# First attention of a fused four-layer kernel: exponentials by head on ScalarE, a minimum as bias, scores issued one sample ahead

**Trace summary.** How to read it: one execution, slowest core, us unless ns; L and a number is a source line. 1 busy time by engine, 2 the same in 40 slices (tenths; PEclk the granted TensorE clock), 3 DMA queues, 4 the chain that set the end, 5 groups by cost and what they waited for, 6 DMA issues and landing times. The chain is left out here.

```text
span 1210.6 us, 21455 instructions
## 1 busy us (share of the span) xinstructions
PE 915.9 (76%) x7784; PEld 763.3 (63%) x7784; DVE 681.3 (56%) x1560; ACT 454.3 (38%) x847; POOL 415.9 (34%) x395
## 2 busy tenths in 40 slices
PE   0793388888875433999927999999999999907776
PEld 0452277677764332888716999898998999803343
DVE  3409588999874620212224566666666665537865
ACT  0223245455542251111113445445454554317621
POOL 2008444444432464700024344353444432110024
PEclk9976689999985555999965999999999999957767
DMA  9300000000004213545200000000000000000002
GB/s 186 106 1 0 1 2 2 0 0 0 0 1 148 84 38 104 188 153 176 89 19 10 1 11 4 7 10 0 8 0 8 5 1 1 1 0 1 1 24 51
DMA packets 33076, 43.54 MB, mean 36 GB/s; under 512 B 8944, under 2 KB 27394, under 8 KB 33028
## 3 DMA queue, kind: packets, MB, share of 16 engines
q1 hardware_dynamic: 23536, 33.67, 9.4%
q0 software_dynamic: 8256, 8.34, 2.7%
q10 hardware_dynamic: 1236, 0.91, 0.3%
HBM read 34.21 MB, written 9.04 MB: 36 GB/s over the span
## 5 line engine op out<-in xcount | busy, mean ns | idle before, releaser
L1556 DVE TENSOR_TENSOR ta_o_lo<-ps,ta_o_hi 128x552 fp32r<-128x552 f32 x128 | 93.7, 732 | 138.6 <-ACT ta_o_hi L1418 138.6
L1418 ACT ACTIVATE ta_o_hi<-ps 128x552 fp32r<-128x552 f32 x128 | 81.4, 636 | 211.3 <-PE ps L1347 211.3
L1364 PE MATMUL ps<-ta_o_hi,tied_w_hi 128*128 128x276 f32 x512 | 155.1, 303 | 0.4 <-DVE ta_o_lo L1556 0.4
L1366 PE MATMUL ps<-ta_o_hi,tied_w_lo 128*128 128x276 f32 x512 | 148.4, 290 | 0.0
L1365 PE MATMUL ps<-ta_o_lo,tied_w_hi 128*128 128x276 f32 x512 | 148.4, 290 | 0.0
L1682 POOL TENSOR_TENSOR ta_e<-ta_e,ta_rc 69x552 f32<-69x552 f32 x64 | 71.0, 1109 | 157.0 <-DVE ta_rc L1544 156.8
L706 POOL TENSOR_TENSOR at_e<-at_e,at_rc 69x552 f32<-69x552 f32 x64 | 69.5, 1106 | 96.3 <-DVE at_rc L656 96.3
L1364 PEld LDWEIGHTS ps<-ta_o_hi,tied_w_hi 128*128 128x128 f32 x512 | 96.8, 189 | 6.6 <-issue 6.1
L1365 PEld LDWEIGHTS ps<-ta_o_lo,tied_w_hi 128*128 128x128 f32 x512 | 97.1, 190 | 0.0
L1366 PEld LDWEIGHTS ps<-ta_o_hi,tied_w_lo 128*128 128x128 f32 x512 | 96.8, 189 | 0.0
L1345 PE MATMUL ps<-ta_at_hi,ta_xhi 69*128 69x276 f32 x256 | 78.3, 306 | 6.7 <-DVE ta_at_lo L1549 3.8
(11 more groups left out here) (248 smaller groups left out, 2178.5 us busy)
## 6 DMA issues: line engine op xcount, KB each, us to landing
w<-in_L_ffn_W SPq DMA_DIRECT2D x16, 1024.0 KB, 8.0
ex_tied_w<-in_L_attn_weight POOLq DMA_DIRECT2D x4, 1024.0 KB, 9.3
img_hi<-in_x SPq DMA_DIRECT2D x4, 576.0 KB, 11.7
expert_rows<-zero SPq DMA_DIRECT2D x4, 552.0 KB
ex_x<-expert_rows SPq DMA_DIRECT2D x8, 276.0 KB
expert_outputs<-ex_y SPq DMA_DIRECT2D x8, 276.0 KB
img_lo<-in_x SPq DMA_DIRECT2D x2, 576.0 KB, 18.4
out<-H SPq DMA_DIRECT2D x8, 144.0 KB
```

The lines of the kernel that those rows point to most:

```text
L1364: pe.matmul(o, w_hi, o_hi, start=(g == 0 and t == 0), stop=False)
L1366: x = pe.matmul(o, w_lo, o_hi, start=False, stop=(g == 3 and t == 7))
L1418: return act.activation(dst, src, ACT.Copy)
L1556: dve.tensor_tensor(r(ol), vb[:, :, 0:CW].rearrange("p j (h t) -> p j h t", h=4), r(oh), ALU.subtract).then_inc(s_ol, 1)
```

**Timings so far.**

| what | value |
|---|---|
| time, median of 3 (lowest to highest) | 1213.49 us (1211.51 to 1216.58) |
| the profiled execution: time, span | 1212.33 us, 1210.6 us |
| PE, DVE, ACT, POOL busy over the span | 76%, 56%, 38%, 34% |
| busy in the 100 us from 200 to 300: PE, DVE, ACT, POOL | 86.70, 91.22, 52.24, 42.73 us |
| TensorE clock granted in that stretch | 1.00 of full |
| one subtraction of the maximum on DVE (L645), 69x552 | 729 ns |
| one exponential on ACT (L574), 69x552, from SBUF to SBUF | 656 ns (mean) |

**Reference program.**

```python
h = h + _L0_attn_ref(_layernorm(h, axis=-1), L0_attn_w_qkv, L0_attn_w_proj, L0_attn_b_proj)

def _L0_attn_ref(x, w_qkv, w_proj, b_proj):     # x: 32 x 69 x 256, 16 heads of 16
    SCALE = HEAD_DIM ** (-0.5)                  # 1/4
    qkv = jnp.einsum('bnc,cd->bnd', x, w_qkv)
    ...
    attn = jnp.einsum('bhqd,bhkd->bhqk', q, k) * SCALE
    attn = jax.nn.softmax(attn, axis=-1)
    out = jnp.einsum('bhqk,bhkd->bhqd', attn, v)
    out = out.transpose(0, 2, 1, 3).reshape(B, N, C)
    return jnp.einsum('bnc,cd->bnd', out, w_proj) + b_proj
```

**Patch.** The queries are copied out of PSUM with a factor of -1/4, so the scores in PSUM are -S/4. DVE takes only the minimum of each head's row, and no longer subtracts. ACT takes exp(-x + minimum) straight from PSUM with the minimum as its bias; as a bias is one number for each partition, this is one instruction for each head, of 69 columns, so eight for a unit where there was one. A unit is now two banks of the scores (`a`) and no longer half of the columns of all four banks; the order of the heads in `oT` and in the value tiles is changed to fit. The scores of a sample stand right behind the first turn of the sample before, and wait for the exponentials of that sample (`s_exp`) where they waited for the subtraction. On ACT each unit's exponentials stand by themselves between the copies.

```diff
@@ scores, on PE
-                    pe.wait_ge(s_sub, n)
+                    pe.wait_ge(s_exp, n)
...
@@ weigh, on PE
-                                          k.vp[q][:, j, 8 * m + 4 * c + r, :],
+                                          k.vp[q][:, j, 8 * c + 4 * m + r, :],
...
@@ pair, on PE
                 turn(i, q, 0, 0)
+                scores(i, q, 1)
                 if prev:
                     project(bi, bq, use(i, q, PROJ))
-                drained(pe, FIRST[V, 0] if isinstance(i, int) and (i, q) == (0, 0) else use(bi, bq, V))
                 turn(i, q, 0, 1)
                 if nxt:
                     values(nq, use(i, q, V))
+                drained(pe, FIRST[V, 0] if isinstance(i, int) and (i, q) == (0, 0) else use(bi, bq, V))
                 weigh(i, q, 0)
-                if nxt:
-                    scores(ni, nq, 0)
                 if prev:
                     back(bq, use(i, q, PROJ), use(i, q, BACK))
                 turn(i, q, 1, 0)
+                if nxt:
+                    drained(pe, FIRST[Q, 1] if isinstance(i, int) and (i, q) == (0, 0) else use(bi, bq, Q))
+                    scores(ni, nq, 0)
                 if two_on:
                     turn_tokens(i + 1, q, use(i, q, HT))
                 turn(i, q, 1, 1)
...
                 weigh(i, q, 1)
-                if nxt:
-                    drained(pe, FIRST[Q, 1] if isinstance(i, int) and (i, q) == (0, 0) else use(bi, bq, Q))
-                    scores(ni, nq, 1)
                 if two_on:
                     heads_of(q, K, use(i, q, K))
...
@@ exps, on ACT
-            def exps(i, q, j):
-                for m in range(2):
-                    e = eb[2 * j + m]
-                    act.wait_ge(s_sub, unit(i, q, 2 * j + m) + 1)
-                    act.activation(e[:], e[:], ACT.Exp, scale=HD ** -0.5).then_inc(s_exp, 1)
+            def exps(i, q, j, a):
+                u = 2 * j + a
+                act.wait_ge(s_mx, unit(i, q, u) + 1)
+                for c in range(2):
+                    for h in range(4):
+                        g, o = h // 2, 2 * c + h % 2
+                        x = act.activation(eb[u][:, NT * (4 * c + h):NT * (4 * c + h) + NT],
+                                           sc[0:NT, 2 * a + g, NT * o:NT * o + NT], ACT.Exp, scale=-1.0,
+                                           bias=mx[u][:, 4 * g + o:4 * g + o + 1])
+                x.then_inc(s_exp, 1)
...
@@ pair, on ACT
                 turned(i, q, 0, 0)
+                exps(i, q, 1, 0)
                 turned(i, q, 0, 1)
-                exps(i, q, 1)
                 if prev:
                     with_bias(pT[bq], use(i, q, PROJ))
+                exps(i, q, 1, 1)
                 out_heads(i, q, 0)
                 turned(i, q, 1, 0)
+                if nxt:
+                    exps(ni, nq, 0, 0)
                 if two_on:
                     to_sb(hT[q], use(i, q, HT))
                 turned(i, q, 1, 1)
                 if nxt:
-                    exps(ni, nq, 0)
+                    exps(ni, nq, 0, 1)
                 out_heads(i, q, 1)
                 if two_on:
-                    to_sb(qT[q], use(i, q, Q))
+                    to_sb(qT[q], use(i, q, Q), NEG)
                     to_sb(kT[q], use(i, q, K))
...
@@ less_max becomes least, on DVE
-            def less_max(i, q, j):
...
-                    dve.tensor_reduce(x, s, X, ALU.max).then_inc(s_mx, 1)
-                    dve.wait_ge(s_mx, n + 1)
-                    e = eb[u][:].rearrange("p (r e t) -> p r e t", r=4, e=2)
-                    dve.tensor_tensor(e, s, x.unsqueeze(3).broadcast_to([NT, 4, 2, NT]),
-                                      ALU.subtract).then_inc(s_sub, 1)
+            def least(i, q, j):
+                dve.wait_ge(s_S, sample(i, q, j) + 1)
+                for a in range(2):
+                    dve.tensor_reduce(mx[2 * j + a][:].rearrange("p (r h) -> p r h", r=2),
+                                      sc[0:NT, 2 * a:2 * a + 2, :].rearrange("p r (h t) -> p r h t", h=4),
+                                      X, ALU.min).then_inc(s_mx, 1)
...
@@ pair, on DVE
-                less_max(i, q, 1)
+                least(i, q, 1)
                 if two_on:
                     ln_stats(i + 1, q)
-                sums(i, q, 1)
+                sums(i, q, 1, 0)
+                if two_on:
+                    ln_apply(i + 1, q)
                 if nxt:
                     v_pad(nq, use(i, q, V))
-                if two_on:
-                    ln_apply(i + 1, q)
+                sums(i, q, 1, 1)
+                if nxt:
+                    least(ni, nq, 0)
                 if prev:
                     add_proj(bi, bq, use(i, q, BACK))
                 if nxt:
-                    less_max(ni, nq, 0)
-                    sums(ni, nq, 0)
+                    for a in range(2):
+                        sums(ni, nq, 0, a)
```

More of the change, by code:

```diff
@@ L364, in attention @@
         s_kd = sem("s_at_kd")
-        s_S, s_mx, s_sub, s_exp, s_sum, s_rc, s_nrm = (
-            sem(f"s_at_{n}") for n in ("scores", "max", "sub", "exp", "sum", "recip", "norm"))
+        s_S, s_mx, s_exp, s_sum, s_rc, s_nrm = (
+            sem(f"s_at_{n}") for n in ("scores", "least", "exp", "sum", "recip", "norm"))
         s_T, s_te, s_PV, s_xa = (sem(f"s_at_{n}") for n in ("turned", "turned_sb", "pv", "out_sb"))
@@ L372, in attention @@
         LAST = PAIRS - 1
+        NEG = -HD ** -0.5
         HT, Q, K, V, PROJ, BACK = range(6)
@@ L548, in _ @@
                     scores(0, 0, 0)
-            scores(0, 0, 1)
             all_pairs(pe, pair)
@@ L558, in copy, with to_sb @@
                 return act.activation(dst, src, ACT.Copy)
-            def to_sb(dst, u):
+            def to_sb(dst, u, scale=1.0):
                 b = filled(act, u)
-                copy(dst[:].rearrange("p c t -> p (c t)"), b[:, 0:2 * W2T]).then_inc(s_drained[u[0]], 1)
+                act.activation(dst[:].rearrange("p c t -> p (c t)"), b[:, 0:2 * W2T], ACT.Copy,
+                               scale=scale).then_inc(s_drained[u[0]], 1)
             def with_bias(dst, u):
@@ L581, in out_heads @@
                 act.wait_ge(s_PV, sample(i, q, j) + 1)
-                copy(oT[q][:, :, NT * j:NT * j + NT].rearrange("p (m c) t -> p m c t", m=2),
+                copy(oT[q][:, :, NT * j:NT * j + NT].rearrange("p (c m) t -> p m c t", m=2),
                      vb.rearrange("p m (c t) -> p m c t", c=2)).then_inc(s_xa, 1)
@@ L606, in _ @@
                 to_sb(hT[q], FIRST[HT, q])
-                to_sb(qT[q], FIRST[Q, q])
+                to_sb(qT[q], FIRST[Q, q], NEG)
                 to_sb(kT[q], FIRST[K, q])
-            exps(0, 0, 0)
+            for a in range(2):
+                exps(0, 0, 0, a)
             all_pairs(act, pair)
@@ L632, in ln_apply, with sums @@
                 x.then_inc(s_hn, 1)
-            def less_max(i, q, j):
[L635 to L641, removed]
-                    dve.tensor_reduce(x, s, X, ALU.max).then_inc(s_mx, 1)
-                    dve.wait_ge(s_mx, n + 1)
-                    e = eb[u][:].rearrange("p (r e t) -> p r e t", r=4, e=2)
-                    dve.tensor_tensor(e, s, x.unsqueeze(3).broadcast_to([NT, 4, 2, NT]),
-                                      ALU.subtract).then_inc(s_sub, 1)
[L648 to L656, removed]
+            def least(i, q, j):
[4 more added lines that the diff above has]
+                                      X, ALU.min).then_inc(s_mx, 1)
+            def sums(i, q, j, a):
+                u = 2 * j + a
+                n = unit(i, q, u)
+                dve.wait_ge(s_exp, n + 1)
+                dve.tensor_reduce(sm[u][:], eb[u][:].rearrange("p (h t) -> p h t", h=8), X,
+                                  ALU.add).then_inc(s_sum, 1)
+                dve.wait_ge(s_sum, n + 1)
+                dve.reciprocal(rc[u][:], sm[u][:]).then_inc(s_rc, 1)
             def v_pad(q, u):
@@ L689, in _ @@
             v_pad(0, FIRST[V, 0])
-            less_max(0, 0, 0)
-            sums(0, 0, 0)
+            least(0, 0, 0)
+            for a in range(2):
+                sums(0, 0, 0, a)
             all_pairs(dve, pair)
```

**Predicted.** ACT's list was taken to bound the first attention's loop: 1.4, 0.72, 3.4, 1.5 and 0.1 make 7.1 us per sample, 14.2 per pair against 13.66, 8 us more over 15 pairs. Forecast 1221 us, range 1203 to 1240.

**Outcome.** New time over old: 1.0309, so slower.

The changed kernel takes 1255.36 us (1246.37 to 1265.25, four executions) against 1215.03 us for the kernel before in the same comparison: a ratio of 1.0309, 95% interval 1.0243 to 1.0374, so about 40 us slower by the medians. The execution with the profile took 1246.37 us, the shortest of the four; its span is 1244.6 us against 1210.6, so the two traces account for 34.0 us.

A forecast was written before the change was run, and what follows sets the result against it.

The forecast's parts named there:

- DVE stops being the limit, and the kernel gets slower: First attention's loop: four subtractions, 2.9 us per pair, leave DVE, busy 91% before; chance of a slower kernel 0.57.
- the price of an exponential: On ACT, 69 columns with a bias: about 0.30 us alone, about 0.20 us in a burst, 1.7 us for eight.
- PE's and DVE's freed time doesn't enter: First attention's loop: ACT waits for scores and minimum in each half, so its list sets 14.2 us per pair against 13.66.
- the clock, which the forecast left at full speed without saying so: TensorE in the first attention's loop: the prediction gave no term for its clock in the 14.2 us per pair.
- The rival of the forecast: ACT's exponentials at 0.16 us in a burst save 1.3 us per pair: loop 12.9 us, kernel near 1202; chance of faster 0.25.

**Why the prediction was wrong.**

**The main cause of the outcome.** The eight short exponentials of a unit (eight heads) take 1.76 us; one instruction of 552 columns, with the minimum of one head as the bias of all eight and everything else as in the change, took 0.72. The eight stand between the scores and ScalarE's copy of the turned tokens (at_hT), for which PE waits. PE idles for 2.01 us there in each pair of the steady stretch, and in every second one of these TensorE's clock then falls to half. One instruction for a unit alone brought the kernel from 1255.4 to 1217.1 us; that copy alone, put ahead of the exponentials, brought it to 1226.0 us; the kernel before takes 1215.0.

**Right: DVE stops being the limit, and the kernel gets slower.** The forecast had 2.9 us a pair leave DVE and gain nothing. DVE fell from 91.2 to 63.9 us busy in the 100 us from 200 to 300, and the time rose from 1215.0 to 1255.4 us. DVE still counts through its order: with one exponential for a unit, both waits that PE had left were for DVE.

**Right: the price of an exponential.** The forecast put it at about 0.30 us from start to end and 1.7 us for eight; the trace has 0.337 and 1.76. By the Trainium skill, ScalarE: Activation LUTs, section What ACT_TABLE_LOAD costs, an activation with a bias read from memory takes about 280 ns and 0.833 ns a column, which makes an estimate of 337 ns for 69 columns; the trace agrees. The same section gives an overlap of about 93 ns for neighbours. Here eight of 337 ns took 1.76 us, an overlap of (8 x 0.337 - 1.76) / 7 = 0.13 us, and the measurement decides.

**Wrong in its reason, small in its size: "PE's and DVE's freed time doesn't enter", the loop is ACT's list at 14.2 us.** A pair at full clock took 14.57 us: on PE, 11.72 us of work and waits of 2.01 and 0.83 us. (Before, a pair of 13.66 us held 11.87 us of work on PE, the same wait of 0.8 us, and three of 0.25 to 0.4 us, which the change removed.) ACT's list didn't need 14.2 us: with all 32 short exponentials kept and only the copy of the tokens put ahead of one burst, such a pair took 13.98 us. Taking 4.2 us a pair from ACT, with one exponential for a unit, shortened that pair by only 0.8 us, the amount by which PE's longer wait shrank. The forecast added up the length of ACT's chain, but didn't look for what PE, whose list is in order, had to wait for: the copy of the tokens, which the change moved behind the exponentials, and the turning back of the projection, which waits for DVE's copy of the values. Over 15 pairs this step accounts for 15 x (14.57 - 13.66) = 13.7 us where 8 were forecast.

**The step that failed by most: the clock, which the forecast left at full speed without saying so.** With 2 us of idle PE in each pair the granted clock fell to 0.93 of full on average from 200 to 300 us, and a pair in which it fell took 16.16 us. In the two traces the loop's 15 pairs grew by 28.3 us (232.7 against 204.4); 13.7 of that is the full-clock pair, and the other 14.6 us lie in the pairs in which the clock fell. With spare multiplications on PE that filled the idle time, the clock stayed at 1.00 and the kernel took 1240.1 us, although a pair had become 0.34 us longer. The Trainium skill, TensorE: Matmul & The Clock Gate, section Part 1: The HAM clock gate (the "warmup" mystery), says that the throttled state is the default and activity releases it; the traces agree so far, with a clock of 0.53 behind the wait of 2.01 us and 1.1 us of work, and 1.00 once the idle time was filled.

**The rival of the forecast**, an exponential of 0.16 us in a burst and a loop of 12.9 us, is out: it cost 0.22 us, and even with one instruction for a unit the full-clock pair stayed at 13.78 us, held there by two other waits of PE.

**What stays open.** Of the 34.0 us between the two profiled executions 28.3 lie in the loop's 15 pairs; about 2.3 follow up to the last weighing, and the cause of the last 3.4 us, behind it, is open. The other executions of the changed kernel took at least 8 us more, with a lower mean clock (0.837 to 0.843 against 0.853); where they lost it isn't shown. When exactly the clock falls isn't settled: with the values' copy put ahead of the normalising on DVE, PE's waits were shorter in each pair, and yet the clock was lower (0.80) and the kernel slower (1263.7 us).

**What to carry to other kernels.**

Splitting an instruction to use a per-partition operand multiplies its fixed cost, and what counts is where the longer burst stands: list what waits behind it in the same in-order engine, and put copies that feed TensorE ahead of it. For every engine of a loop, busy time plus waits gives the period; so for the one with the most work, name each wait before summing up another engine's chain. Where a change opens new idle time on TensorE, price the pair at both levels of the clock before trusting a sum at full speed.

**What the runs showed of the hardware.**

- Ten spare multiplications a pair on TensorE, 2.62 us of work without use, made the kernel about 15 us faster by the medians, as the clock stayed at 1.00 where it had been 0.93 from 200 to 300 us.
- From 209 us to the end of the loop, waits of 2.01 us on TensorE in each pair went with a fall of the clock in every second pair only, in a regular alternation of 16.16 and 14.56 us; with waits of at most 1.5 us in each pair and another spacing it fell more often, to 0.80 on average.
- An exponential of 69x69 from PSUM with a bias took 337 ns from start to end, and a burst of eight 0.22 us for each; one of 69x552 took 718 ns.
